# Raw weight loads issued from ScalarE's queue in place of SyncE's, in a fused long convolution and MXINT8 feed-forward kernel

### Which function is being tuned?

```python
# x: (8, 512, 1024), ctx: (8, 512, 1024); 64 heads of 8 channels
kv = jnp.einsum('bhil,bhjl->bijhl', k_, v_)                 # k = v = ctx
y = irfft(rfft(kv, n=2048) * rfft(ssm_kernel, n=2048), n=2048)[..., :1024]
out = y + kv * D[None, None, None, :, None]
out = jnp.einsum('bijhl,bhil->bjhl', out, q_)               # q = layernorm(x)
x = x + tanh(g_xattn) * out

def mx_quant(x):                                            # blocks of 32 along the contraction
    amax = max(abs(block)); scale = exp2(floor(log2(amax)) - 6)
    return clip(round(x / scale), -128, 127) * scale

h = mx_layernorm(layernorm(x), ln_w, ln_b)
h = gelu(mx_quant(h) @ mx_quant(W1).T + b1)
h = mx_quant(h) @ mx_quant(W2).T + b2
x = x + tanh(g_ffn) * (residual + h)
```

### What does the change do?

`load_w` for tiles 0 and 1 stays with SyncE, ahead of the heads. For tiles 2 to 31 it moves to ScalarE's program, with the same wait for the maximum two tiles before; in an iteration of a head it stands behind `copy_k`, `squares` and `high_half`, and ahead of `ln_apply` or `take_q`.

```diff
@@ block.sync @@
             def load_w(n):
-                if n >= 2:
-                    sp.wait_ge(w_max_ready, n - 1)
-                sp.dma_start(w_raw[n % 2], w_m[n]).then_inc(w_loaded[n % 2], 16)
+                sp.dma_start(w_raw[n], w_m[n]).then_inc(w_loaded[n], 16)
...
                 if h >= 9 and h % 4 == 1 and (h - 9) // 4 < EARLY:
                     turn_early((h - 9) // 4)
-                for n in maxima_of[h - 1] if h >= 1 else []:
-                    if n + 2 < 2 * W_TILES:
-                        load_w(n + 2)
                 if h == maxima_heads[-1] + 1:
                     for j in range(3):
                         load_w2(j)
@@ block.scalar @@
+            def load_w(n):
+                act.wait_ge(w_max_ready, n - 1)
+                act.dma_start(w_raw[n % 2], w_m[n]).then_inc(w_loaded[n % 2], 16)
+
...
                 if h + 1 < heads:
                     squares(h + 1)
                     high_half(h + 1)
+                for n in maxima_of[h - 1] if h >= 1 else []:
+                    if n + 2 < 2 * W_TILES:
+                        load_w(n + 2)
                 if t + 1 < tiles:
                     if h % TILE_HEADS == 0:
                         ln_apply(t + 1)
```

### What does the profiler show before the change?

How to read it: one execution, slowest core, us unless ns; L and a number is a source line. 1 busy time by engine, 2 the same in 40 slices (tenths; PEclk the granted TensorE clock), 3 DMA queues, 4 the chain that set the end, 5 groups by cost and what they waited for, 6 DMA issues and landing times. The chain is left out here.

```text
span 2006.4 us, 29505 instructions
## 1 busy us (share of the span) xinstructions
PE 1904.8 (95%) x11680; PEld 1499.5 (75%) x11680; DVE 1694.4 (84%) x2075; ACT 755.7 (38%) x1036; POOL 962.3 (48%) x1035
## 2 busy tenths in 40 slices
PE   6999999999999999999955969999999999999998
PEld 5988888888888898889843736667676666666673
DVE  6899999998898889898859799888888888898843
ACT  3333333333333433333302604444444444444440
POOL 4888899887899999999960000000000000000000
PEclk9999999999999999999978979999999999999999
DMA  6544545555554655555438411222221212212111
GB/s 245 192 171 155 169 157 181 199 213 213 213 199 137 204 181 171 193 181 195 147 112 327 178 49 58 64 74 74 74 74 64 60 57 74 74 54 64 53 43 74
DMA packets 99274, 271.75 MB, mean 135 GB/s; under 512 B 41472, under 2 KB 41472, under 8 KB 90944
## 3 DMA queue, kind: packets, MB, share of 16 engines
q1 hardware_dynamic: 99136, 269.86, 39.3%
HBM read 218.91 MB, written 42.53 MB: 130 GB/s over the span
## 5 line engine op out<-in xcount | busy, mean ns | idle before, releaser
L307 PE MATMUL y_ps<-kk_hi,slab 128*128 128x352 f32 (+6 forms) x3328 | 896.9, 351 | 15.5 <-issue 10.6
L307 PEld LDWEIGHTS y_ps<-kk_hi,slab 128*128 128x128 f32 x3328 | 595.7, 189 | 85.7 <-issue 12.1
L307 PE MATMUL y_ps<-kk_lo,slab 128*128 128x512 f32 (+6 forms) x1664 | 580.7, 349 | 0.0
L937 PE MATMUL acc_ps<-w_T,arena 128*128 128x512 bf16 x2048 | 444.5, 379 | 0.0
L922 PE MATMUL l_ps<-f_xq_T,w_T 128*128 128x256 bf16 x3584 | 398.9, 275 | 19.3 <-ACT arena L981 14.7
L922 PEld LDWEIGHTS l_ps<-f_xq_T,w_T 128*128 128x128 bf16 x3584 | 352.8, 99 | 66.3 <-ACT arena L981 15.2
L937 PEld LDWEIGHTS acc_ps<-w_T,arena 128*128 128x128 bf16 x2048 | 200.4, 98 | 238.4
L1221 POOL TENSOR_TENSOR f_rstd<-f_var_eps,f_neg_half 128x1 f32<-128x1 f32 x28 | 15.4, 549 | 707.3 <-DVE f_var_eps L1037 707.3
L307 PEld LDWEIGHTS y_ps<-kk_lo,slab 128*128 128x128 f32 x1664 | 314.1, 189 | 34.4
L981 ACT ACTIVATE arena<-l_ps,f_b 128x256 bf16<-128x256 f32 x512 | 213.7, 474 | 237.8 <-PE l_ps L922 232.8
L495 DVE TENSOR_TENSOR upper<-y_ps,q_ext 128x768 f32<-128x768 f32 (+1 forms) x128 | 155.8, 1217 | 79.8 <-PE y_ps L307 74.2
(11 more groups left out here) (125 smaller groups left out, 2062.7 us busy)
## 6 DMA issues: line engine op xcount, KB each, us to landing
slab<-taps_scratch SPq DMA_DIRECT2D x128, 512.0 KB, 4.8
arena<-in_w_m SPq DMA_DIRECT2D x32, 1024.0 KB, 6.4
arena<-x_scratch SPq DMA_DIRECT2D x60, 512.0 KB, 4.0
k_ext<-in_ctx_e SPq DMA_DIRECT2D x64, 384.0 KB, 3.5
arena<-in_w SPq DMA_DIRECT2D x17, 1024.0 KB, 7.1
x_tile<-in_x_t SPq DMA_DIRECT2D x32, 512.0 KB, 6.3
x_scratch<-x SPq DMA_DIRECT2D x32, 512.0 KB, 4.5
out_t<-arena SPq DMA_DIRECT2D x32, 512.0 KB, 2.6
```

The source lines that it names most:

```text
L307: mm = nc.tensor.matmul(y_ps[:, y_base + begin:y_base + end], slab[s][:, half, d * P:(d + 1) * P], kk_part[s][:, begin - d * PAIR:end - d ...
L937: mm = nc.tensor.matmul(acc_ps[s][:, c * 512:(c + 1) * 512], hidden[g % 2][:, k, s * P:(s + 1) * P], w2_T[:, k, c * 512:(c + 1) * 512], st ...
```

### What were the times without the change?

| what | value |
|---|---|
| median of 3 runs | 2006.51 us (2004.93 to 2008.56) |
| profiled execution, its own time | 2008.35 us |
| its span in the trace | 2006.4 us |
| granted TensorE clock, mean | 0.982 of full speed |
| TensorE (PE) busy | 1904.8 us, 95% |
| TensorE weight load (PEld) busy | 1499.5 us, 75% |
| VectorE (DVE) busy | 1694.4 us, 84% |
| ScalarE (ACT) busy | 755.7 us, 38% |
| GpSimd (POOL) busy | 962.3 us, 48% |
| raw weight load `arena<-in_w_m` | 32 issues of 1024 KB, median 6.4 us from issue to landing |

### What was predicted before the run?

Weight-load landings were taken to be on the path from 340 to 560 us, where TensorE does not set the pace alone. About +1.5 us in some five pairs of heads, +7 us, gave 2013.5 us, range 2004.5 to 2020.

### Did it help?

About level: a run takes 0.4% less time than it did.

| | before | after |
|---|---|---|
| median, measured beside each other, 6 runs each | 2006.55 us (2003.79 to 2009.10) | 1998.65 us (1997.35 to 2000.01) |
| ratio after / before, 95% interval | | 0.996 (0.9947 to 0.9973) |
| span of the profiled execution | 2006.4 us | 1995.6 us |
| mean granted TensorE clock | 0.982 | 0.984 |

The change makes the kernel faster by 0.4%, some 8 us. The forecast was slower by 0.35%.

What follows compares the result with a forecast made beforehand.

Steps and rivals of the forecast that it cites:

- What bounds the stretch: From 340 to 560 us, weight-load landings are on the path: VectorE's 19.8 us of waits return as TensorE's 7.9 us gaps.
- When ScalarE issues the load: ScalarE issues after its high-half cast ends (441.01, 455.08 us): 1.7 us later for the first kind, 0.8 us the second.
- The sum from that step on: About +1.5 us for a pair of heads, in some five pairs without slack from 340 to 560 us: +7 us.
- The strongest way to the other side: Second queue runs weights beside x1 store and x load, landing 2 to 3 us earlier; gaps vanish, about 2000 us.
- Even heads: The load for the maximum at 444.52 us, already waiting 0.72 us, starts 1.7 us later and regains at most part.

### Why was the prediction wrong?

**The main cause of the outcome.** Before the change the raw weight load of every odd head was issued 1.34 us behind the k load, with k, the x1 store and an x tile (1.4 MB) ahead of it in SyncE's queue. It landed 9.6 us after the k load's issue, and VectorE, which wants it in the same iteration, stood still for 2.58 us. From there the delay went by the low half to TensorE, which started the next head 1.10 us late. With the change the load is issued together with the k load, lands after 6.9 us, and the wait at odd heads is gone. One pair of heads takes 30.87 us in place of 32.18 us, and 14 heads take 9.6 us less. Three runs bear this out: with the loads left on SyncE's queue but issued right behind the k load, the kernel took 2000.25 us against 2005.43 us; with only the odd heads' loads moved to ScalarE it took 1998.09 us; with loads 2 to 31 left out it took 1999.08 us, no less than the changed kernel's 1998.65 us.

**What bounds the stretch: right.** The prediction said that TensorE does not set the pace alone from 340 to 560 us, that a load is issued and needed within one iteration, and that VectorE's 19.8 us of waits come back as TensorE's 7.9 us of gaps by a late low half. The waits fell to 6.6 us and the gaps to 0.6 us together, and the time followed.

**When ScalarE issues the load: wrong, and this is the step that failed.** The prediction let the load start when the cast ahead of it in the program ends (441.01 and 455.08 us in the trace of before), 1.7 us later than SyncE at even heads and 0.8 us later at odd ones. The trace of the changed kernel has cast and issue at 449.88 us both, and at another head at 435.08 and 435.09 us: the transfer is issued while the 2.13 us cast runs. Nothing in the program makes the issue wait for the cast, as `load_w` waits only for a maximum that is long taken. So the load came 1.38 us earlier at odd heads (from 1.34 us behind the k load to 0.04 us ahead of it), not 0.8 us later. For an instruction that the sequencer carries out itself, a nop that increments a semaphore in its example, the Trainium skill says in "PSUM — Partial Sum Buffer", section "Engine vs sequencer instructions": "the sequencer only waits for prior instructions to be *dispatched* to the engine, not to complete". This trace agrees for the issue of a transfer, with 0.01 us between the two starts.

**The sum from that step on: right in the landings, wrong in their price.** The prediction added 1.5 us for each of some five pairs of heads (7.5 us, put down as 7) and came to 2013.5 us. With a wait for the end of the cast put ahead of the load, which makes the assumed order real, the kernel took 2014.98 us, 1.0041 of before (1.0027 to 1.0056). There the first load of an even head landed 7.2 us after the k load's issue in place of 5.6 us, 1.6 us later, where a start 1.7 us later, less a small part given back, was assumed. The odd heads' loads landed after 8.7 to 10.3 us in place of 9.6 to 11.1 us, where "as before, or up to 1 us earlier" was said. But that the time comes within 1.5 us of the forecast is in part luck. In the traces TensorE was idle for only 1.6 us more than before the change, and some 3.5 us more went to a lower granted clock, which stood in no term of the sum; 14 heads took 4.9 us more in all, and not 7. The sign, though, hung on the one step: 2.1 us in the moment of issue are worth 16 us in this kernel (1998.65 against 2014.98 us).

**The strongest way to the other side: right in its effect, wrong in its cause.** The prediction gave about 2000 us for it and a chance of 0.14, by a second queue that lets the weights run beside the x1 store and the x tile. The time was 1998.65 us and the gaps did vanish, but no second queue is needed: one queue with the load ahead of those transfers gave 2000.25 us, ratio 0.9966 (0.9953 to 0.9979) against 0.996 (0.9947 to 0.9973). Nor is a second queue enough: with it and the late issue the kernel was slower than before. The page "DMA: Bandwidth & Descriptors" of the Trainium skill, section "Issuing engines are not separate DMA queues", has transfers of all issuing engines interleave on the same 16 DMA engines, and a second issuer save only the time to initiate them. The profiles agree that they share: at an odd head the k load took 7.0 us to land beside the weights and 3.6 us before. The weights land 2.7 us earlier there; 1.38 us of that is the earlier issue, and the rest comes with their place ahead of the x1 store and the x tile.

**Even heads: right in direction.** The load there lands 0.7 us later with the change (6.3 in place of 5.6 us), and VectorE's wait at the maximum grew from 0.72 to 1.47 us. It cost nothing that can be seen: with these loads kept on SyncE's queue the time was 1998.09 us, and 1998.65 us with all moved. VectorE has room for it once the 2.58 us of the odd heads are gone, as it now waits 10.1 us for TensorE in that stretch.

### What carries over to other kernels?

Here a transfer written behind a 2.13 us cast on ScalarE was issued as the cast began; it came after the cast only when a semaphore wait made it so. Take the start of such a transfer from the last wait ahead of it, and look in a trace whether that holds. In a queue with one issuer, look first at what stands ahead of the transfer that someone needs soonest: moving that issue ahead of two others gave here what a second queue gave. And where an engine that isn't the busiest waits for a transfer once in an iteration, follow the wait to the busiest engine before calling it slack: here 2.58 us of VectorE's were 1.3 us of the kernel's at one pair of heads.

### What did the runs show of the hardware that was not expected?

A transfer and a cast of 2.13 us that stand one behind the other in ScalarE's program started 0.01 us apart (435.08 and 435.09 us), and a single issue of a weight tile took 0.35 us from ScalarE's queue, against 0.43 us and, as the fourth in a row behind k, the x1 store and the x tile, 1.29 us from SyncE's. Being fourth is not enough to explain it: with the weights issued right behind k, the x tile is the fourth and took 0.43 us. The cause stays open.

In the kernel with the load behind the cast, TensorE's clock fell in stretches where it had stayed at full speed before. Busy times of three stretches of that kernel, with the clock in the third column from the end:

```profile
446.00:466.00 20.00, 18.45 (x98) 16.89 (x99) 16.48 (x13) 7.47 (x9) 17.77 (x19) 0.91 0.71 274
448.00:450.00 2.00, 2.00 (x8) 2.00 (x8) 0.14 (x1) 1.25 (x2) 2.00 (x4) 0.50 0.99 410
466.00:480.00 14.00, 14.00 (x76) 12.38 (x74) 12.80 (x15) 3.28 (x3) 9.75 (x12) 1.00 0.43 129
```

From 448 to 450 us the granted clock is 0.50, the lower of the two levels, 1.2 GHz in place of 2.4. The fall comes right behind a gap of 1.70 us before the matmul at 447.55 us, and comes once more, with the same mean of 0.91 from 513 to 532 us, behind a gap of 1.73 us. At 0.09 of 20 us it costs about 1.8 us each time, together most of the 4.9 us by which 14 heads are longer in this kernel than before the change. A gap of 1.70 us alone doesn't bring it: the same kernel has one before 413.98 us, and the kernel before the change has one of 1.72 us before 542.61 us, and the clock stays at 1.00 behind both. What makes the difference stays open.
